# The first score mask of the first layer moved ahead of the normalisation of x1 on VectorE

## What was changed

In the part of VectorE's list called `opening`, the step `mask_scores(0, 0)` is moved one place up, ahead of `normalise_x1()`. It waits for the scores of `bilinear(0, 0)` and for the mask tile, multiplies the scores out of PSUM with the mask (L865), which frees the bank, and adds two 128-column parts (L869), which releases `exponential(0, 0)` on ScalarE. `normalise_x1` waits for the root from GpSimd (L1170) and writes x1 (L989). The instructions themselves are the same.

```diff
                     project(0, 2)
                     block_stats()
                     project(0, 3)
+                    mask_scores(0, 0)
                     normalise_x1()
-                    mask_scores(0, 0)
                     project(0, 4)
                     mask_scores(0, 1)
                     x1_transposed(0)
```

## What the kernel has to compute

```python
# block 1: two layers of masked bilinear attention
for l in range(2):
    u_left  = h @ (h @ W_left[l].T).T / sqrt(384)
    u_right = h @ (h @ W_right[l].T).T / sqrt(384)
    u = u_left * adj_tri + u_left * diag_mask + u_right * adj_tri.T
    e = exp(u) * adj
    ctx = (e / (e.sum(-1) + 1e-10)) @ (h @ W_lin[l].T + b_lin[l])
    h = relu(layer_norm(ctx, ln_a[l], ln_b[l]))
x1 = layernorm(x + h)
# block 2: 12 heads of 32 features, masked by adj
q, k, v = x1 @ Wq + bq, x1 @ Wk + bk, x1 @ Wv + bv
probs = softmax(where(adj > 0, q @ k.T / sqrt(32) + beta * adj, -9e15))
out = layernorm(x1 + probs @ v)
```

## The kernel as it stood

| what | value |
|---|---|
| median of 3 runs | 1826.43 us (1824.59 to 1829.19) |
| profiled execution: its own time | 1831.44 us |
| profiled execution: its span | 1829.6 us |
| mean granted TensorE clock | 0.984 of full speed |
| TensorE matmul busy | 1761.1 us, 96% |
| VectorE busy | 1407.4 us, 77% |
| ScalarE busy | 997.0 us, 54% |
| GpSimd busy | 558.8 us, 31% |
| chain that ended last | TensorE 77%, VectorE 12%, issue 4%, ScalarE 3%, GpSimd 2% |

### Profiler output for the unedited kernel

How to read it: one execution, slowest core, us unless ns; L and a number is a source line. 1 busy time by engine, 2 the same in 40 slices (tenths; PEclk the granted TensorE clock), 3 DMA queues, 4 the chain that set the end, 5 groups by cost and what they waited for, 6 DMA issues and landing times.

```text
span 1829.6 us, 45614 instructions
## 1 busy us (share of the span) xinstructions
PE 1761.1 (96%) x13338; PEld 1640.8 (90%) x13338; DVE 1407.4 (77%) x4365; ACT 997.0 (54%) x2860; POOL 558.8 (31%) x774
## 2 busy tenths in 40 slices
PE   8999999999999999999999999999999999999975
PEld 7899899999999989999999999999999999999963
DVE  4778778778778778778778778778778778778773
ACT  3265655565655565655565655565655565655554
POOL 2223223233223233223233223233223233223212
PEclk8999999999999999999999999999999999999986
DMA  5123232223232223232223232223232223232212
GB/s 176 40 63 90 75 83 58 69 70 89 75 83 57 69 71 89 75 82 58 69 72 89 75 83 58 69 72 89 75 83 58 69 70 89 75 83 57 70 47 67
DMA packets 132123, 136.74 MB, mean 75 GB/s; under 512 B 21632, under 2 KB 119680, under 8 KB 132096
## 3 DMA queue, kind: packets, MB, share of 16 engines
q1 hardware_dynamic: 132096, 136.41, 28.0%
HBM read 48.24 MB, written 12.58 MB: 33 GB/s over the span
## 4 chain that ended last, share of the span: by engine, by line
PE 77%; DVE 12%; issue 4%; ACT 3%; POOL 2%; SPq 1%; DMA 1%; DVEq 0%; POOLq 0%; ACTq 0%
PE psum L343 19%; PE psum L345 19%; PE psum L344 19%; PE psum L377 10%; PE psum L512 5%; PE psum L393 3%; DVE u_sb L865 2%; DVE u_sb L869 2%; DVE stats_sb L974 2%; POOL root_sb L1170 1%; DVE n_lo_sb L853 1%; PE psum L469 1%; PE psum L402 1%; SPq L280 1%; ACT n_hi_sb L637 1%
## 5 line engine op out<-in xcount | busy, mean ns | idle before, releaser
L697 ACT ACTIVATE probs_sb<-scores_sb,neg_max_sb 128x256 f32<-128x256 f32 x768 | 381.6, 499 | 105.6 <-DVE neg_max_sb L1026 105.5
L1026 DVE CUSTOM_DVE_ANT_0 scores_sb<-psum,amask_sb 128x256 f32<-128x256 f32 x768 | 288.8, 419 | 112.2 <-PE psum L512 80.7
L343 PE MATMUL psum<-act_hi_sb,w_hi_sb 128*128 128x256 f32 x1152 | 337.9, 293 | 4.6 <-DVE w_lo_sb L823 4.1
L345 PE MATMUL psum<-act_hi_sb,w_lo_sb 128*128 128x256 f32 x1152 | 326.8, 284 | 0.0
L344 PE MATMUL psum<-act_lo_sb,w_hi_sb 128*128 128x256 f32 x1152 | 326.7, 284 | 0.0
L377 PE MATMUL psum<-ident_sb,probs_sb 128*128 128x128 f32 x1536 | 234.9, 279 | 7.9 <-DVE neg_max_sb L1026 3.7
L343 PEld LDWEIGHTS psum<-act_hi_sb,w_hi_sb 128*128 128x128 f32 x1152 | 221.1, 192 | 17.4 <-issue 17.3
L618 ACT ACTIVATE probs_t_sb<-psum 128x512 f32<-128x512 f32 x320 | 185.3, 589 | 89.2 <-PE psum L377 73.3
L344 PEld LDWEIGHTS psum<-act_lo_sb,w_hi_sb 128*128 128x128 f32 x1152 | 221.5, 192 | 0.0
L345 PEld LDWEIGHTS psum<-act_hi_sb,w_lo_sb 128*128 128x128 f32 x1152 | 221.1, 192 | 0.0
L377 PEld LDWEIGHTS psum<-ident_sb,probs_sb 128*128 128x128 f32 x1536 | 175.8, 141 | 36.9 <-DVE neg_max_sb L1026 11.1
(11 more groups left out here) (111 smaller groups left out, 4491.7 us busy)
## 6 DMA issues: line engine op xcount, KB each, us to landing
qk_stack_sb<-qk_sb SPq DMA_DIRECT2D x1152, 64.0 KB, 2.0
xt_raw_sb<-xt SPq DMA_DIRECT2D x32, 384.0 KB, 3.5
x_rows_sb<-x SPq DMA_DIRECT2D x32, 384.0 KB, 3.1
out<-o_sb SPq DMA_DIRECT2D x32, 384.0 KB, 2.7
adj_rows_sb<-adj SPq DMA_DIRECT2D x32, 256.0 KB, 2.6
adjt_rows_sb<-adjt SPq DMA_DIRECT2D x32, 256.0 KB, 2.6
scores_sb<-w_gnn SPq DMA_DIRECT2D x2, 576.0 KB, 6.7
probs_sb<-w_gnn SPq DMA_DIRECT2D x2, 576.0 KB, 7.8
```

The costliest lines, as they stand in the source:

```text
L343: nc.tensor.matmul(dst, a_hi, b_hi, start=first, stop=False)
L345: return nc.tensor.matmul(dst, a_lo, b_hi, start=False, stop=last)
L697: last = nc.scalar.activation(probs[:, k % 3, i, :], scores[:, k % 3, i, :], ACT.Exp, bias=neg_max[:, k, i:i + 1], scale=-1.0, accum_out=p ...
L1026: last = nc.vector.tensor_tensor_reduce(out=scores[:, h % 3, i, :], in0=ring("qk", h)[:, i * S:(i + 1) * S], in1=amask[:, i, :], scale=-1. ...
```

## A guess before measuring

TensorE was taken to bound the kernel, busy 96% of the span. From 1826.4 us, removing two stalls (16.1 + 7.8 = 23.9 us) leaves 1802.5; with 2 us allowance 1804.5 us, range 1798 to 1818.

## Measured

The kernel now needs 1.6% less time.

The changed kernel took 1797.22 us (median of 4 runs, 1796.02 to 1801.16) against 1826.47 us for the kernel before on the same chip: 29.3 us less, ratio 0.9842 with a 95% interval of 0.9822 to 0.9863 (25 to 33 us). The profiled execution took 1796.08 us, its span is 1794.2 us.

The account below looks back on a forecast made before the run.

Parts of the forecast that it names:

- 16.1 + 7.8 = 23.9 us: TensorE's waits on lin_lo (third x1 transposes) and x1t_lo (first query/key product) both go: about 0.77 us in each of 31 graphs.
- I allow 2 us for part of it returning as other waits: Allowance on the whole time for part of the saving coming back as other waits: 1802.5 us becomes 1804.5.
- Timing of the steps: Exponential 1.6 us earlier, x1 up to 0.1 us later, lin_lo ending about 1008.2, second mask by 1009.6, x1t_lo before 1010.5.
- Almost inside the root wait: On VectorE, the mask's product (0.55 us) and addition (0.29 us) nearly fit its 0.95 us idle wait for GpSimd's root.
- The slower end: Mask and root slow each other or scores come later, x1 misses TensorE's transposes by 1 us: 1833 us; slower, chance 0.03.

## Review

### Why the prediction missed its size

The direction was right, and so was the place: the kernel became faster by what two stalls of TensorE cost in each of 31 bodies. The time came out at 1797.2 us where 1804.5 (1798 to 1818) was forecast, 29.3 us won instead of 22 and 0.8 us below the range.

**The main cause of the gain.** In the kernel before, the first mask ran behind the normalisation of x1 and so released ScalarE's exponential late, and ScalarE works in a fixed order. The copy of lin_hi (the high part of `project(0, 4)`) stood behind that exponential, so VectorE's lin_lo (its remainder) freed a PSUM bank 0.66 us too late for the third pair of x1 transposes: the first stall. VectorE's second mask stood behind lin_lo; its addition began 0.04 us after a GpSimd subtraction and took 0.84 us instead of 0.29, and x1t_lo came 0.30 us too late for the first query/key product: the second stall. The copies of x1t_hi (the high part of the transposed x1) stood behind the exponential as well, by way of GpSimd's product and a split copy. That cost nothing yet in the kernel before, but it is the next limit: with only the lin_hi copy put ahead, the product waited for them and came 0.44 us late.

Moving the mask ahead released the exponential 1.47 us earlier (measured from the first x1 transpose), both stalls went, and the stretch from that transpose to the product fell from 2.76 to 1.75 us, 31 x 1.01 = 31.3 us. With the mask left late and only ScalarE's lin_hi and x1t_hi copies put ahead of what hangs on it, the kernel took 1797.3 us against 1826.6 us, the whole gain: the late mask cost TensorE time only through what stood behind its exponential.

**The step that failed: "16.1 + 7.8 = 23.9 us".** The two stalls were sized by the idle time in the wait rows, 0.49 + 0.23 us in the traced body. TensorE's instructions overlap, so an idle time that begins at the recorded end of the one before leaves out the overlap. A transpose is recorded as 0.27 us, but starts 0.11 us after the one before it. The third pair started 1.09 us after the first one before and 0.43 us after it now: 0.66 us, not 0.49; with a slower restart of that pair (0.37 us to the next step instead of 0.31) it makes 0.71 us. The product came 1.30 us after the values' matmuls began, now 1.00: 0.30 us, not 0.23. Together 1.01 us where the sum had 0.77 (the two wait rows over 31 bodies, whose first has longer waits than the rest). That is 31.3 us in place of 23.9; with the 2 us of allowance below, the forecast was 9.4 us short of what the traces show and 7.3 us short of the measured time. The Trainium skill, page "Perfetto Trace Analysis", section "Tensor Engine Instruction (MATMUL, LD_WEIGHTS)", says that the end of a TensorE instruction is estimated and not observed. No run here shows how the recorded end is made; what the rows show is that recorded durations of 0.27 us stand 0.11 us apart. The size of a stall is therefore read from start to start, against the spacing of the same instructions without a wait.

**"I allow 2 us for part of it returning as other waits".** Nothing returned: the body fell from 54.82 to 53.81 us, by exactly what the stretch fell.

**Timing of the steps.** Most of this held. Forecast were an exponential 1.6 us earlier (1.47 measured), an x1 later by up to 0.1 us (0.14), lin_lo done 0.3 us before the first transpose (0.28) and the second mask done 1.1 us after it (1.08). The last was in part luck: the forecast didn't consider the meeting with GpSimd that had stretched this addition. The product was forecast to want x1t_lo at about 1010.5, 2.03 us after the first transpose; it came at 1.75, which is the size of the stalls again.

**"Almost inside the root wait".** True, but it doesn't carry the gain. With the same order and VectorE made to wait for the root first, so that it idled 1.07 us, the kernel took 1802.2 us against 1829.5, 27 us of gain, which the times don't tell from the full one. x1 had about 1.2 us of slack towards the transposes and the mask had none, so the order alone pays; filling the wait is worth 0.05 us a body in that trace. Taking the wait away in the old order did as well (1797.7 us against 1829.5, in a kernel that leaves out the root and so has a wrong x1), and there too the mask starts 1.04 us earlier.

**What was missed: the second stall's cause.** The prediction took x1t_lo to be late because lin_lo was late. In the kernel before, VectorE's addition of the second mask takes 0.84 us instead of 0.29, because it runs beside GpSimd's e_lo subtraction. With only this overlap removed from the kernel before, the kernel took 1816.0 us instead of 1826.6: 10.7 us (7 to 13), where the 0.30 us a body of the second stall make 9.3 us. With the mask's addition alone put back behind x1, the overlap returned, and with it (0.31 us at the product) and 0.18 us at the transposes half of the gain was lost (1816.2 us against 1829.5). The change thus also won by parting the two operations. And where only the lin_hi copy was put ahead, the overlap was all but gone too (the addition took 0.32 us), but the x1t_hi copies still stood behind the late mask: 1814.6 us against 1829.5. The two ways have to be closed together.

**The slower end** that the prediction named, mask and root slowing each other until x1 is late, didn't occur: the root took 0.72 us before and after, and x1 was done 1.04 us before the first transpose.

### To carry to other kernels

When two steps of an in-order engine can be swapped, compare the slack of both consumers, and follow each through the fixed lists of the other engines: here the step with 1.2 us of slack went ahead of the one that three engines stood behind. Size a stall of a pipelined engine from start to start, not by the idle time printed, which was about a quarter too small here. Look at the same instruction's shortest and longest duration: a small operation that sometimes takes nearly three times its time may be meeting one on another engine. Here one wait that parted the two won 10.7 us.

### What the runs showed of the hardware

A VectorE addition of two SBUF tensors of 128x128 took 0.29 us alone and 0.84 us when a GpSimd `tensor_tensor` of 0.74 us had begun 0.04 us ahead of it; it ended 0.14 us after GpSimd's end. It happened in 31 of the 128 additions of the kernel before and in one of the changed kernel. In the run with the root's wait ahead of the mask it was GpSimd that paid: the addition began 0.02 us earlier than the subtraction, kept its 0.29 us, and the subtraction took 0.86 us in place of 0.74.

```profile
995.11 0.29 DVE L869 TENSOR_TENSOR u_sb<-u_sb 128x128 f32<-128x128 f32 x1
...
995.13 0.86 POOL L1241 TENSOR_TENSOR e_lo_sb<-u_sb,e_hi_sb 128x256 fp32r<-128x256 f32 x1 [0.53 <-ACT e_hi_sb L660]
```

The Trainium skill, page "SBUF — State Buffer", section "SBUF: two separate sides", says that VectorE operations with two SBUF inputs and GpSimd operations that read SBUF share a pair of ports as an exclusive lock that the first to start holds until it ends. These rows agree that whoever starts second is held up, but by less than the whole rest of the first: VectorE lost 0.55 us where GpSimd still had 0.70 us to run, GpSimd 0.12 us where VectorE had 0.27. In the eight traces 156 of these additions were held up, and every one ended 0.14 or 0.15 us after GpSimd's recorded end: one that began 0.35 us behind GpSimd took 0.54 us, one that began 0.56 us behind 0.32 us. One that began 0.70 us behind, as in the changed kernel, kept its 0.29 us. The masks' products (L865), which read one operand from PSUM, kept 0.55 to 0.56 us in every body shown, also beside GpSimd's subtraction in the changed kernel.

In every trace some bodies are 0.6 us longer than the others (in the changed kernel 54.4 instead of 53.8 us): 4 of 31 in the kernel before, 2 in the changed kernel, 1 to 12 in the others, 10 of them with the root's wait removed. Where they are many, the waits of the head transposes on neg_max are longer too; this is the row of the run with the root's wait removed, against 2.5 us in 3 times in the changed kernel:

```profile
PE psum L377 <- DVE neg_max_sb L1028: 8.0, 14, 1.3
```

What decides it wasn't tried. It moves a run by up to about 5 us (8 x 0.6), so differences of that size between the kernels that won everything are not read here.
